# Four message-passing layers on one core: norms and splits of the dense stage in groups and pieces, beneath TensorE's products

**Trace summary.** How to read it: one execution, slowest core, us unless ns; L and a number is a source line. 1 busy time by engine, 2 the same in 40 slices (tenths; PEclk the granted TensorE clock), 3 DMA queues, 4 the chain that set the end, 5 groups by cost and what they waited for, 6 DMA issues and landing times. The chain is left out here.

```text
span 6471.3 us, 90519 instructions
## 1 busy us (share of the span) xinstructions
PE 4680.4 (72%) x25880; PEld 3137.8 (48%) x25881; DVE 2656.4 (41%) x5995; ACT 1449.9 (22%) x2542; POOL 3123.8 (48%) x3318
## 2 busy tenths in 40 slices
PE   1755555555555538888888888889599599899898
PEld 0444444444444435555555555556244344444444
DVE  4666666666666644444444444442311400000000
ACT  2111111111111123333333333331211201111000
POOL 3177777777777737777777777772000000000000
PEclk5855555555555568888888888886799799999999
DMA  3432233323323324444444444441444165555555
GB/s 98 170 93 92 93 92 93 93 92 93 93 93 93 94 79 131 134 133 132 132 131 130 130 130 130 130 130 41 140 155 158 39 218 193 168 193 193 170 193 155
DMA packets 337459, 817.56 MB, mean 126 GB/s; under 512 B 126730, under 2 KB 147748, under 8 KB 321174
## 3 DMA queue, kind: packets, MB, share of 16 engines
q1 hardware_dynamic: 218110, 516.64, 23.8%
q0 software_dynamic: 105568, 215.74, 12.2%
q10 hardware_dynamic: 13696, 84.07, 3.5%
HBM read 700.32 MB, written 114.23 MB: 126 GB/s over the span
## 5 line engine op out<-in xcount | busy, mean ns | idle before, releaser
L852 POOL DMA_INDIRECT e_rows<-scratch_table,e_staged x1616 | 1524.6, 943 | 658.1 <-issue 492.2
L1267 POOL DMA_INDIRECT e_rows<-scratch_table,e_staged x1616 | 1537.2, 951 | 587.6 <-issue 485.2
L171 PE MATMUL e_win<-e_onehot,e_rows 128*128 128x64 f32 x3232 | 783.0, 424 | 987.7 <-DMA e_rows<-scratch_table,e_staged 966.8
L171 PEld LDWEIGHTS e_win<-e_onehot,e_rows 128*128 128x128 f32 x3232 | 720.2, 328 | 1057.3 <-issue 1027.3
L1565 PE MATMUL c_sums<-ring,parts 128*128 128x512 bf16 (+1 forms) x3822 | 790.1, 368 | 80.9 <-DMA c_bias<-in_conv_b 80.9
L1375 DVE TENSOR_TENSOR e_z<-e_p,e_rows 128x512 f32<-128x512 f32 x404 | 279.3, 691 | 1155.1 <-PE e_p L1318 956.6
L1789 POOL DMA_DIRECT2D c_w<-in_convT x3 | 1.6, 535 | 1442.5 <-POOLq L77 1442.5
L1565 PEld LDWEIGHTS c_sums<-ring,parts 128*128 128x128 bf16 x3822 | 361.8, 98 | 490.1 <-DMA c_bias<-in_conv_b 81.5
L171 PEld LDWEIGHTS e_win<-e_onehot,e_msg 128*128 128x128 f32 x3232 | 477.2, 212 | 247.8 <-issue 218.0
L1298 PE MATMUL e_p<-h,we 64*128 64x512 f32 x808 | 282.8, 782 | 364.0 <-DMA h<-in_edge_T 359.9
L208 DVE TENSOR_SCALAR e_onehot<-e_iota,dst_rel,weight 128x64 f32<-128x64 f32 x1616 | 443.2, 336 | 244.7 <-issue 244.1
(11 more groups left out here) (236 smaller groups left out, 4792.2 us busy)
## 6 DMA issues: line engine op xcount, KB each, us to landing
ring<-scratch_counts SPq DMA_DIRECT2D x336, 896.0 KB, 4.7
h<-in_time_rows SPq DMA_DIRECT2D x101, 1024.0 KB
e_rows<-scratch_table,e_staged POOLq DMA_INDIRECT x3232
h<-in_edge_T SPq DMA_DIRECT2D x101, 512.0 KB, 4.2
scratch_counts<-h ACTq DMA_DIRECT2D x12, 3136.0 KB, 10.4
scratch_counts<-type_mem ACTq DMA_DIRECT2D x12, 3136.0 KB, 10.4
scratch_table<-table_tile SPq DMA_DIRECT2D x49, 512.0 KB, 2.6
ring<-scratch_counts SPq DMA_DIRECT2D x28, 224.0 KB, 2.9
```

Source lines behind the costliest of these rows:

```text
L171: last = nc.tensor.matmul(win[:, 0:W], rows[:, j, :], onehot[:, j, :], start=(j == 0), stop=(j == J - 1))
L852: pool.indirect_dma_start(rows[:, half * NB + b, j, :], None, A["table0"], bass.IndirectOffsetOnAxis(ap=staged[:, half, b * J + j:b * J + ...
L1267: pool.indirect_dma_start(rows[:, half * NB + b, j, :], None, A["table1"], bass.IndirectOffsetOnAxis(ap=staged[:, half, b * J + j:b * J + ...
```

**Starting point.**

| | us |
|---|---|
| median of 3 runs | 6476.04 |
| lowest and highest of them | 6473.61, 6477.31 |
| the profiled execution | 6473.09 |
| its span, first to last record | 6471.3 |
| PE busy, DVE busy, ACT busy, POOL busy | 4680.4, 2656.4, 1449.9, 3123.8 |

**Reference program.**

```python
edge_index = jnp.stack([src, dst])
h = jnp.maximum(_layernorm(x, axis=-1), 0.0)
x = x + _L0_gnn_ref(h, ...)      # per-relation products, gated, summed over edges
h = jnp.maximum(_layernorm(x, axis=-1), 0.0)
x = x + _L1_gnn_ref(h, ...)      # relu([h[src], edge features] @ Wn1 + bn1) @ Wn2 + bn2, summed, plus h
h = jnp.maximum(_layernorm(x, axis=-1), 0.0)
x = x + _L2_gnn_ref(h, ...)      # sum over edges of h[src] @ W_msg.T + b + emb[type], then a GRU cell
h = jnp.maximum(_layernorm(x, axis=-1), 0.0)
x = x + _L3_gnn_ref(h, ...)      # three graph convolutions, D^-1/2 (A+I) D^-1/2 h W^T + b, relu between
```

**Modification.**

- The dense stage works in 17 groups of three tiles (the last has one) with four PSUM banks instead of two. `bn2_row` gets one more column, of ones, set by POOL at the block's start: the bias product (129 columns now) also gives the degree, and the 49 products for degrees go. For each group DVE makes `dinv`, adds to `x`, and runs the norm and the split of earlier groups, each a step further: sum and difference of group u, variance, reciprocal and product of group u - 1, first subtraction of u - 2, second of u - 3. ACT does squares, roots and the bf16 copies in the same manner. The clipping at zero moves from ACT into DVE's product. The root and reciprocal of `dinv` come at the end.
- The three parts have one memory for the whole kernel (`parts_mem`); tiles of the edge stages and of the setup borrow it before. For that the L1 edge stage loads its indices from the input `src_cols` in HBM instead of `src_idx` in SBUF.
- split2 is gone. In n3, PE waits for the weights and the bias sums behind the first product.
- In n3, each GRU step ends with the first half of the next norm for its chunk: DVE sums the row and takes the difference (`center`), ACT squares, DVE sums the squares.
- n4 and split3 are gone. The first convolution stage begins with the rest of the norm on DVE (`norm_pieces`) and the split on ACT (`split_pieces`), piece by piece; PE's first product waits for the third part of a piece before it uses it (`ready`).
- In all three convolution stages PE waits for the weights behind the first product. Seven more semaphores are made in each.

```diff
-                    sp.dma_start(staged[:, half, :], src_idx[:, bass.ds(r * (NB * J), NB * J)]).then_inc(index_in[half], 16)
+                    sp.dma_start(staged[:, half, :], A["src_cols"][:, bass.ds(r * (NB * J), NB * J)]).then_inc(index_in[half], 16)
...
+                pool.memset(bn2_row[:, D:D + 1], 1.0).then_inc(s_ones, 1)
...
+                pe.wait_ge(s_ones, 1)
+                for u in range(THIRDS):
+                    if u >= 4:
+                        pe.wait_ge(s_x, u - 3)
+                    for i, t in enumerate(third(u)):
+                        to = pO[:, u % 4, i * (D + 1):(i + 1) * (D + 1)]
+                        nc.tensor.matmul(to[:, 0:D], acc[:, t * P:(t + 1) * P], wn2[:, :], start=True, stop=False,
+                                         skip_group_check=True)
+                        last = nc.tensor.matmul(to, typeT[:, t * P:(t + 1) * P], bn2_row[:, :], start=False, stop=True,
+                                                skip_group_check=True)
...
+                        dve.wait_ge(s_O, u + 1)
+                        nc.vector.tensor_scalar(of(dinv, u).unsqueeze(2), got[:, :, D:D + 1], 1.0, 1.0, ALU.add, ALU.max)
+                        nc.vector.tensor_tensor(of(x, u), of(x, u), got[:, :, 0:D], ALU.add).then_inc(s_x, 1)
...
+                    v = u - 1
+                    if 0 <= v < THIRDS:
+                        dve.wait_ge(s_squared, v + 1)
+                        nc.vector.tensor_reduce(of(ssq, v), square[:, v % 2, 0:len(third(v)), :], AXX, ALU.add).then_inc(s_ssq, 1)
+                    if u < THIRDS:
+                        dve.wait_ge(s_x, u + 1)
+                        nc.vector.tensor_reduce(of(mean, u), of(x, u), AXX, ALU.add).then_inc(s_sum, 1)
+                    if 0 <= v < THIRDS:
+                        dve.wait_ge(s_ssq, v + 1)
+                        nc.vector.tensor_scalar(of(var, v), of(ssq, v), 1.0 / D, EPS, ALU.mult, ALU.add).then_inc(s_var, 1)
+                    if u < THIRDS:
+                        dve.wait_ge(s_sum, u + 1)
...
+                    if 0 <= u - 3:
+                        w = u - 3
+                        dve.wait_ge(s_part[1], w + 1)
+                        g = gap[:, w % 3, 0:len(third(w)), :]
+                        nc.vector.tensor_tensor(g, g, of(left_parts[1], w), ALU.subtract).then_inc(s_gap[1], 1)
...
+                    if 0 <= u - 2 < THIRDS:
+                        w = u - 2
+                        dve.wait_ge(s_part[0], w + 1)
+                        if w >= 3:
+                            dve.wait_ge(s_part[2], w - 2)
+                        nc.vector.tensor_tensor(gap[:, w % 3, 0:len(third(w)), :], of(h, w), of(left_parts[0], w),
+                                                ALU.subtract).then_inc(s_gap[0], 1)
...
+                        nc.vector.scalar_tensor_tensor(of(h, v), of(h, v), 0.0,
+                                                       of(rstd, v).unsqueeze(2).to_broadcast([P, len(third(v)), D]),
+                                                       ALU.max, ALU.mult).then_inc(s_h, 1)
...
+                    if 0 <= u - 3 < THIRDS:
+                        w = u - 3
+                        act.wait_ge(s_gap[0], w + 1)
+                        part(1, w, gap[:, w % 3, 0:len(third(w)), :])
+                    if 0 <= u - 4:
+                        w = u - 4
+                        act.wait_ge(s_gap[1], w + 1)
+                        part(2, w, gap[:, w % 3, 0:len(third(w)), :])
...
+                        if u >= 2:
+                            act.wait_ge(s_ssq, u - 1)
+                        nc.scalar.activation(square[:, u % 2, 0:len(third(u)), :], of(h, u), ACT.Square).then_inc(s_squared, 1)
+                    if 0 <= v < THIRDS:
+                        act.wait_ge(s_h, v + 1)
+                        part(0, v, of(h, v))
...
                 pe.wait_ge(loaded[j], c * 16 + 16)
+                if ready is not None:
+                    pe.wait_ge(ready, j + 1)
...
-            parts = [sbuf(l2, f"parts2{k}", [P, NT, D], BF16)[:, :, :] for k in range(3)]
-            split_all("split2", parts)
+            parts = left_parts
...
-                    pe.wait_ge(weights_in[0], 112)
...
                         if not before:
+                            pe.wait_ge(weights_in[0], 112)
+                            pe.wait_ge(s["bias"], 2)
...
                             act.wait_ge(s["x"], u + 1)
+                            act.wait_ge(s["centered"], u + 1)
+                            nc.scalar.activation(square[:, 0, 0:before, :], h[:, bass.ds(u * 4, before), :],
+                                                 ACT.Square).then_inc(s["squared"], 1)
...
+                        if before:
+                            center(c - 1, before)
+
+                    def center(u, before):
+
+                        at = bass.ds(u * 4, before)
+                        dve.wait_ge(s["x"], u + 1)
+                        nc.vector.tensor_reduce(mean[:, at], x[:, at, :], AXX, ALU.add).then_inc(s["summed"], 1)
+                        dve.wait_ge(s["summed"], u + 1)
+                        nc.vector.scalar_tensor_tensor(h[:, at, :], mean[:, at].unsqueeze(2).to_broadcast([P, before, D]),
+                                                       -1.0 / D, x[:, at, :], ALU.mult, ALU.add).then_inc(s["centered"], 1)
+                        dve.wait_ge(s["squared"], u + 1)
+                        nc.vector.tensor_reduce(ssq[:, at], square[:, 0, 0:before, :], AXX, ALU.add).then_inc(s["ssq"], 1)
...
-            s = norm_sems(st, "n4")
...
-                norm_vector(dve, s, h, extra_scale=dinv)
...
-        split_all("split3", parts[0])
...
-                    pe.wait_ge(weights_in[0], w_base + 32)
 
                     def step(c, k, tiles, before):
                         if tiles:
-                            product(pe, s, above, loaded, ring, digit_ring, now, sums, c, k, tiles, True)
-                        if before:
+                            product(pe, s, above, loaded, ring, digit_ring, now, sums, c, k, tiles, True,
+                                    s_part[2] if first_conv and not before else None)
+                        if not before:
+                            pe.wait_ge(weights_in[0], w_base + 32)
...
+                        act.wait_ge(s_norm, 1)
+                        nc.scalar.activation(std[:, :], var[:, :], ACT.Sqrt).then_inc(s_norm, 1)
+                        for j in range(PIECES + 2):
+                            if j < PIECES:
+                                act.wait_ge(s_h0, j + 1)
+                                nc.scalar.activation(now[0][:, piece(j), :], h[:, piece(j), :], ACT.Copy).then_inc(s_part[0], 1)
+                            for k in (1, 2):
+                                if 0 <= j - k < PIECES:
+                                    act.wait_ge(s_gap[k - 1], j - k + 1)
+                                    nc.scalar.activation(now[k][:, piece(j - k), :], piece_gap[:, (j - k) % 3, :, :],
+                                                         ACT.Copy).then_inc(s_part[k], 1)
...
+                        nc.vector.tensor_scalar(var[:, :], ssq[:, :], 1.0 / D, EPS, ALU.mult, ALU.add).then_inc(s_norm, 1)
+                        dve.wait_ge(s_norm, 2)
+                        nc.vector.reciprocal(rstd[:, :], std[:, :]).then_inc(s_norm, 1)
+                        dve.wait_ge(s_norm, 3)
+                        nc.vector.tensor_tensor(rstd[:, :], rstd[:, :], dinv[:, :], ALU.mult).then_inc(s_norm, 1)
+                        dve.wait_ge(s_norm, 4)
+                        for j in range(PIECES + 2):
+                            if j < PIECES:
+                                nc.vector.scalar_tensor_tensor(h[:, piece(j), :], h[:, piece(j), :], 0.0,
+                                                               rstd[:, piece(j)].unsqueeze(2).to_broadcast([P, PT, D]),
+                                                               ALU.max, ALU.mult).then_inc(s_h0, 1)
+                            if 0 <= j - 2:
+                                g = piece_gap[:, (j - 2) % 3, :, :]
+                                dve.wait_ge(s_part[1], j - 1)
+                                nc.vector.tensor_tensor(g, g, now[1][:, piece(j - 2), :], ALU.subtract).then_inc(s_gap[1], 1)
+                            if 0 <= j - 1 < PIECES:
+                                dve.wait_ge(s_part[0], j)
+                                if j >= 4:
+                                    dve.wait_ge(s_part[2], j - 3)
+                                nc.vector.tensor_tensor(piece_gap[:, (j - 1) % 3, :, :], h[:, piece(j - 1), :],
+                                                        now[0][:, piece(j - 1), :], ALU.subtract).then_inc(s_gap[0], 1)
+                    if first_conv:
+                        norm_pieces()
```

159 lines of the change are left out of this document (93 added, 66 removed).

**After the run.** New time over old: 0.9823, so faster.

| | before | after |
|---|---|---|
| median of the runs, us | 6476.68 | 6361.62 |
| lowest and highest of 4 | 6473.61, 6478.91 | 6358.47, 6365.36 |
| the profiled execution, us | 6473.09 | 6359.73 |
| its span, us | 6471.3 | 6357.9 |

The ratio is 0.9823, with a 95% interval of 0.9808 to 0.9839. The change takes 115 us off by the medians and 113.4 off the spans. Predicted were 121.5 us and a time of 6354.5; the time measured lies 7.1 us above that, inside the range of 6338 to 6374 and inside the likeliest case's own, 6344 to 6366.

A forecast was written before the change was run, and what follows sets the result against it. In the 160.3 us dense stage PE works first, then DVE and ACT, one after the other. Gains 71.0 + 46.6 + 4.2 - 0.3 = 121.5 us off 6473.1 give 6351.6; plus 2.9, 6354.5 us; range for 8 in 10: 6338 to 6374.

The forecast's parts named there:

- the likeliest case: Whole kernel: the forecast without the rivals, chance 0.76, with a range of its own of 6344 to 6366 us.
- The dense stage: From its first product to n3's: degree products gone, norm and split hidden behind PE, which sets the pace; 71.0 us gained.
- Rival B: Dense stage: DVE becomes the bound through waits between its passes, 6367 or 6377 us; chance 0.11.
- The tail: End of the dense stage: the last third part is made 10.6 us after the last product, bounds 5.6 and 16.
- the barrier: Between the dense stage's last copy and SP's issue for n3: 2.3 us, between 2.05 and 3.
- Rival A: Dense stage: the clock rises and DVE's turn of 3.8 us sets the pace, 14 us less, 6340; chance 0.08.
- The weights: Waited for behind first products: some 8 us of n3's wait, and 4.2 us together at the second and third convolutions.
- n3's steps: Half norms hidden behind products except in the last two steps: 5.7 us lost, with nothing taken for a lower clock.
- the sum's term for the low clock: n3's end: products behind PE's new 2.3 us pause may run at low clock; nothing to 9 us, taken as nothing.
- The first convolution: Its start: norm and split done piece by piece, PE starting 10.4 us after the block's start; 46.6 us gained.
- Rival C: L1 edge stage: index loads from HBM come late and make the kernel slower, 6651 us at 23 us a load; chance 0.02.
- Rival D: First products still wait because pieces of counts come slower than PE eats them, at most 6366 us; chance 0.02.

The follow-up runs named there:

- experiment 6: Changed kernel with the dense stage's fp32 bias and degree product made as three bf16 products from the third group on: 6345.93 us, ratio 0.9802.
- experiment 7: Changed kernel with `agg` copied first, `held` copied earlier, ACT's third part ahead in the first convolution, and a smaller first counts transfer: 6346.34 us, ratio 0.9800.
- experiment 1: Changed kernel with ACT's copy of `agg` moved to the head of its n3 step: 6351.76 us, ratio 0.9809.
- experiment 3: Changed kernel with n3's half norms removed and the norm and split ahead of the convolutions as blocks of their own again: 6402.77 us, ratio 0.9889.

**Why the prediction was right, and where it was off.**

**The dense stage.** Right in each step. Degrees gone; PE needs 71.0 us for 49 tiles (71.3 predicted), at the clock of 0.50; groups 4.34 us apart (4.35). DVE's turn was put at 3.8 us; alone it takes 3.52, by experiment 6. The tail is 10.0 us (10.6), the barrier 3.1 us (2.3), the first piece 4.9 us (4.8). Rival B falls: DVE waits 0.73 us a turn, and it takes three passes more to make it the bound.

**Rival A** falls too: the clock stays at 0.50, with 512 bf16 columns more a tile as well. The Trainium skill ("TensorE: Matmul & The Clock Gate", Part 1) has activity release the throttle; this trace does not agree, with PE busy for 70.89 of 70.89 us at half clock. Had the rise come, the stage would have gained little more than experiment 6 shows, by my estimate, since DVE's 3.52 us a turn are next.

**The weights.** 8.1 us at n3 and 1.7 at each of two convolutions were in the rows; put back, they cost 11.7 us in all by the medians; the profile has 8.2 at n3 and 4.0 over the convolutions, and a clock that took part of it back in that execution. No wait for pieces showed up at either start. The convolutions gave back 2.6 us instead of 4.2: PE starts 5.2 and 5.3 us after SP's issue and not 4.9 (4.8 and a little), and at the third one the kernel before had waited 6.9 us, not the 7.3 that I took over from the second.

**n3's steps: the step that failed.** "I take nothing, since they run at full clock now", of the products behind the new pause. The pause was right (2.25 for 2.3), and its second cost had been bounded by 0 and 9 us. But full clock before was a clock without a pause of this length ahead. The earlier trace rows held the hint: behind the pause of 7.90 us two products of 128 columns take 0.80 us, and in experiment 7, where that pause is gone, the same row takes 0.39:

```profile
5029.29 0.39 PE L1760 MATMUL p3M<-agg,wmsg 128*128 128x128 f32 x2
```

The cost is 4.2 to 4.3 us in all four profiles of the changed kernel: 23.6 to 23.7 us from step to step, where two executions with the same pause and no fall have 19.4. The step that failed is the sum's term for the low clock, put at 0 and measured at 4.2; experiment 1 takes it away together with the pause. Why two executions of eight have the pause without the fall stays open.

**The clock at n3's start** was no term at all: 3.2 us in the profiled execution (1.5 in the product, 1.7 in the GRU step), 0.0 to 3.2 over four. This is not settled. Neither the half norms nor the dense groups bring it by themselves, since two executions with both have no dip in the first step, and experiment 3 has it without half norms. That the total came out as near as 7.1 us owes something to luck, since what the clock takes moves by some 3 us from one execution to the next.

**The first convolution.** 10.6 us from its table load to the first product (10.4). That ACT's order sets it was shown by experiment 7: with the third part first it is 8.75.

**Rival C** did not come. POOL waits for indices once in the 101 rounds, at the stage's start, as long as in the earlier trace rows:

```profile
POOL parts L1289 <- DMA parts<-in_src_cols: 95.4, 1, 95.4
```

The dense stage starts 0.7 us earlier than before; that alone would say little, as its start moves by 10 us between executions. **Rival D**: PE waits for no piece behind the first.

**What to carry to other kernels.**

When work is hidden beneath another engine's products, look at the last turn of the loop, where nothing hides it: an engine's list that puts new work ahead of what the next engine waits for costs there twice, the wait and, in six of eight executions here, the clock behind it. Put the copy that releases PE first, and price a new pause of PE with the products behind it at half speed, here 4.2 us behind one of 2.25. And a stage that one engine sets should be asked for its small instructions: a bias product over 16 rows took as much of PE as the one over 128, 0.72 us, and 0.29 of it was to be had back.

**What the runs showed of the hardware.**

- A pause of PE of 2.25 us was followed by a granted clock of 0.52 over 10.75 us in six executions and by 1.00 in two; behind the pauses of 1.17 us in each GRU step it stayed at 1.00 in most, and dipped in one step (0.84 as that step's mean, 10.7 to 10.9 us instead of 9.2) in eight of thirteen profiles: at n3's first step in five, at the second in one, at the fifth in two.
- fp32 products of 128 columns, each with its own weights, kept PE busy for 70.89 of 70.89 us at a clock of 0.50 throughout, and the clock was 0.50 with a bf16 product of 512 columns between them too.
- At that clock an fp32 product over 16 rows takes the same 0.72 us as one over 128 rows, and three bf16 products over 16 rows take 0.43 us together.
- The added bf16 product of 512 columns cost 0.25 us a tile, less than the 0.43 us from one such product to the next at n3's start, at the same clock.
- PE started 3.7 us after the issue of its first 384 KB of counts at n3's start, and 4.9 us after that of 896 KB; at the two later convolutions it was 3.6 to 3.7 us and 4.9 to 5.3.
